# Values and first norms of an attention-style block made group by group, with the 2 MB weight reloads on ScalarE's DMA queue

### What is the reference?

```python
SHIFTS = (-32, -16, -4, -1, 1, 4, 16, 32)          # 9 gates: no shift, and these
def attn(x, gate_W, value_W, gamma, beta):          # x: [4, 8192, 1024]
    v = einsum('bld,ed->ble', x, value_W)
    stacked = stack([v] + [roll(v, -s, axis=1) for s in SHIFTS], axis=2)
    gates = sigmoid(einsum('bld,ed->ble', x, gate_W)).reshape(B, L, 9, D)
    out = sum(stacked * gates, axis=2)
    return layernorm(out) * gamma + beta
def ffn(x, w1, conv_w, conv_b, w2):                 # 1024 -> 4096 -> 1024
    h = bit_linear(x, w1)                           # w scaled by its mean |w|, rounded to -1, 0, 1
    h = silu(depthwise_conv1d(h) + conv_b)          # 3 taps along the tokens
    return bit_linear(h, w2)
x = x + layernorm(attn(layernorm(x), gate_W, value_W, gamma, beta))
x = x + layernorm(ffn(layernorm(x), w1, conv_w, conv_b, w2))
```

### Which lines change?

- The value weights become one more unit at the head of each group: 10 value tiles before the first group's gates, and 8, 8 and 7 at the head of the others. A step is now a value step or a gate step, and there are 330 ticks before the feed-forward stage.
- The first norms of the later tiles are made during the gate steps of the group before, one in 8 ticks, stored to DRAM in bf16 and read back with a transposing DMA.
- The gate and value weights have two buffers where they had three. The 2 MB reloads from bf16 copies are issued on ScalarE's queue, where SyncE's queue had them.
- The values are evicted into the three buffers of the gates (`gr`), and stored from there; a buffer is used again three steps later.
- The feed-forward weights pass through four `wf` buffers where there were two; the first pass starts at tick 24 and takes a chunk every second tick, where it started at tick 81 and took one in each.

```diff
-V_ORDER = list(range(8, NT)) + list(range(8)) + [HALO]
+V_ORDER = [HALO] + list(range(NT))
 NV = len(V_ORDER)
+NSTART = 10
...
 GROUPS = [list(range(8)) + [HALO]] + [list(range(8 * g, 8 * g + 8)) for g in range(1, 4)]
+V_POS = [list(range(NSTART))] + [[8 * g + 2 + i for i in range(8) if 8 * g + 2 + i < NV] for g in range(1, 4)]
+NU = 10 * len(GROUPS)
...
 for _g, _tiles in enumerate(GROUPS):
+    USTART.append(len(STEPS))
+    for _k in V_POS[_g]:
+        V_STEP[_k] = len(STEPS)
+        STEPS.append(("v", _k))
     for _j in range(NJ):
-        GSTART.append(len(STEPS))
+        USTART.append(len(STEPS))
         for _i, _t in enumerate(_tiles):
-            STEPS.append((_g, _j, _i, _t, _q0 + _i))
...
-CSTART = [GSTART[NJ * s[0] + NJ - 1] + 2 + SPACE * s[2] for s in (STEPS[n] for n in LAST)]
+LAST = [max(n for n in range(NG) if STEPS[G_NUM[n]][5] == q) for q in range(NQ)]
+
+CSTART = [G_STEP[STEPS[G_NUM[n]][1], NJ - 1, 0] + 2 + SPACE * STEPS[G_NUM[n]][3] for n in LAST]
...
+LN_AT = {}
+for _g in range(1, 4):
+    for _i, _k in enumerate(V_POS[_g]):
+        LN_AT[USTART[10 * (_g - 1)] + (12 if _g == 1 else 6) + 8 * _i] = _k
...
-T_ABS = 81
-T_TOT = T_ABS + NW + 3
+NWF = 4
+T_ABS = 24
+T_TOT = T_ABS + 2 * NW + 3
 T_QUANT = T_TOT + 6
...
-    gate_t, gate_off = alloc("gate_t", [128, 3, DC, D], BF16)
+    wf, wf_off = alloc("wf", [128, NWF, D], F32)
+    gate_t, gate_off = alloc("gate_t", [128, 2, DC, D], BF16)
     x1T, x1_off = alloc("x1T", [128, 9, DC, 128], BF16)
-    wjunk, _ = alloc("wjunk", [128, D], BF16)
     wq8, _ = alloc("wq8", [128, 2, D], F8)
-    wf, wf_off = alloc("wf", [128, 2, D], F32)
+    top[0] += 2048
+    xv, xv_off = alloc("xv", [128, D], F32)
+    x1b, _ = alloc("x1b", [128, D], BF16)
+    hx, _ = alloc("hx", [128, DC, 2], BF16)
...
-                load_v(n)
-            for tick in range(F0 + FT + TAIL):
+            for tick in range(5, F0 + FT + TAIL):
                 load_v(tick + 5)
 
-                for gi in range(NJ, 4 * NJ):
-                    if tick == GSTART[gi - 2] + 1:
-                        if gi - 3 < NJ:
-                            E.wait_ge(s_gst[gi % 3], 16 * ((gi - 3) // 3 + 1))
-                        if gi < 2 * NJ:
-                            E.wait_ge(s_gst[(gi - NJ) % 3], 16 * ((gi - NJ) // 3 + 1))
-                        E.wait_ge(s_mm, PAIR_V + GSTART[gi - 2])
-                        E.dma_start(out=gate_t[:, gi % 3], in_=gw_d[gi % NJ]).then_inc(s_gld[gi % 3], 16)
-
-                n = tick - 2
-                if 0 <= n < NG:
-                    g, j, i, _, _ = STEPS[n]
-                    if j == NJ - 1 and g < 3 and i < 8:
-                        if g == 0 and i == 0:
-                            for s in range(9):
-                                E.wait_ge(s_xtst[s], 16 * len([k for k in range(24) if x1_slot(k) == s]))
-                        E.wait_ge(s_mm, PAIR_V + n + 1)
-                        E.dma_start(out=x1T[:, i], in_=x1_d[GROUPS[g + 1][i]]).then_inc(s_x1g[i], 16)
+                k = LN_AT.get(tick + 3)
+                if k is not None:
+                    if k > NSTART:
+                        E.wait_ge(s_x1b, k)
+                    E.dma_start(out=xv[:], in_=token_rows(x_d, V_ORDER[k], 0)).then_inc(s_xv, 16)
+
+                for g in range(1, 4):
+                    for i, k in enumerate(V_POS[g]):
+                        if tick == G_STEP[g - 1, NJ - 1, i] + 2:
+                            E.wait_ge(s_mm, G_STEP[g - 1, NJ - 1, i] + 1)
+                            E.wait_ge(s_x1s, 16 * (k - NSTART + 1))
+                            E.dma_start_transpose(out=x1T[:, x1_slot(k)], in_=x1_d[V_ORDER[k]]).then_inc(s_x1t[x1_slot(k)], 16)
...
-                c = tick - (T_ABS - 2)
-                if 0 <= c < NW:
-                    if c >= 2:
-                        E.wait_ge(s_wab, c - 1)
-                    E.dma_start(out=wf[:, c % 2, :], in_=w_chunk(c)).then_inc(s_wld[c % 2], 16)
-                c, odd = divmod(tick - (T_QUANT - 3), 2)
+                c, odd = divmod(tick - (T_ABS - 7), 2)
                 if 0 <= c < NW and not odd:
-                    if c >= 2:
-                        E.wait_ge(s_wq8, c - 1)
+                    if c >= NWF:
+                        E.wait_ge(s_wab, c - NWF + 1)
+                    E.dma_start(out=wf[:, c % NWF, :], in_=w_chunk(c)).then_inc(s_wld[c % NWF], 16)
+                c, odd = divmod(tick - (T_QUANT - 5), 2)
+                if 0 <= c < NW and not odd:
+                    if c >= NWF:
+                        E.wait_ge(s_wq8, c - NWF + 1)
                     else:
-                        E.wait_ge(s_wab, NW)
-                    E.dma_start(out=wf[:, c % 2, :], in_=w_chunk(c)).then_inc(s_wld[c % 2], 16)
+                        E.wait_ge(s_wab, NW - NWF + c + 1)
+                    E.dma_start(out=wf[:, c % NWF, :], in_=w_chunk(c)).then_inc(s_wld[c % NWF], 16)
...
+                for u in range(2, 10):
+                    if tick == max(USTART[u - 1] + 1, 5):
+                        E.wait_ge(s_mm, USTART[u - 1])
+                        E.wait_ge(s_gst[u % 2], 16 * (u // 2))
+                        E.dma_start(out=gate_t[:, u % 2], in_=gate_d[u - 1]).then_inc(s_gsw[u % 2], 16)
...
+                    E.dma_start(out=v_d[r:r + hi - lo, :], in_=gr[lo:hi, s % 3, :]).then_inc(s_vst[s % 3], 16)
...
-                if tick < NG:
-                    n = tick
-                    P = tile_p(STEPS[n][3])
-                    u = 2 * ((PAIR_V + n) % 4)
-                    E.wait_ge(s_mm, PAIR_V + n + 1)
-                    if n >= 3:
-                        E.wait_ge(s_prod, n - 2)
+                if tick < NS:
+                    s = tick
+                    u = 2 * (s % 4)
+                    E.wait_ge(s_mm, s + 1)
+                    if s >= 3:
+
+                        if STEPS[s - 3][0] == "v":
+                            E.wait_ge(s_vst[s % 3], vst_done(STEPS[s - 3][1])[s % 3][1])
+                        else:
+                            E.wait_ge(s_prod, STEPS[s - 3][6] + 1)
+                    if STEPS[s][0] == "v":
+                        E.activation(gr[:, s % 3, :], ps[:, u:u + 2, :], AF.Copy).then_inc(s_ev, 1)
                     else:
-                        E.wait_ge(s_x1t[x1_slot(NV - 3 + n)], 16 * ((NV - 3 + n) // 9 + 1))
-                    E.activation(gr[0:P, n % 3, :], ps[0:P, u:u + 2, :], AF.Sigmoid).then_inc(s_ev, 1)
...
+                if 1 <= tick <= NS and STEPS[tick - 1][0] == "v":
+                    store_v(tick - 1)
+
+                for u in range(10):
+                    if tick == USTART[u] + 3:
+                        if u:
+                            E.wait_ge(s_gsw[u % 2], 16 * ((u + 1) // 2))
+                        else:
+                            for k in range(4):
+                                E.wait_ge(s_val[k], 16)
+                        E.dma_start(out=gw_d[u - 1] if u else vw_d, in_=gate_t[:, u % 2]).then_inc(s_gst[u % 2], 16)
+
+                for u in range(10, NU):
+                    if tick == USTART[u - 1] + 1:
+                        E.wait_ge(s_mm, USTART[u - 1])
+                        if u < 12:
+                            E.wait_ge(s_gst[u % 2], 16 * 5)
+                        E.wait_ge(s_gst[(u % 10) % 2], 16 * ((u % 10) // 2 + 1))
+                        E.dma_start(out=gate_t[:, u % 2], in_=vw_d if u % 10 == 0 else gw_d[u % 10 - 1]).then_inc(s_gld[u % 2], 16)
+
+                k = LN_AT.get(tick - 3)
+                if k is not None:
+                    E.wait_ge(s_x1b, k + 1)
+                    E.dma_start(out=x1_d[V_ORDER[k]], in_=x1b[:]).then_inc(s_x1s, 16)
...
-                c = tick - T_ABS
-                if 0 <= c < NW:
-                    E.wait_ge(s_wld[c % 2], 16 * (c // 2 + 1))
-                    if c:
-                        E.wait_ge(s_wab, c)
-                    E.activation(wjunk[:], wf[:, c % 2, :], AF.Abs, accum_out=wpart[:, c:c + 1]).then_inc(s_wab, 1)
+                c, odd = divmod(tick - T_ABS, 2)
+                if 0 <= c < NW and not odd:
+                    E.wait_ge(s_wld[c % NWF], wld_done(c, False))
+                    E.activation(wf[:, c % NWF, :], wf[:, c % NWF, :], AF.Abs, accum_out=wpart[:, c:c + 1]).then_inc(s_wab, 1)
```

More of the change, by code:

```diff
@@ L195, in semaphores @@
         return [semaphore(f"{n}{i}") for i in range(k)]
[L198 to L202, removed]
+    s_const, s_kpad, s_m2l, s_xv, s_x1s, s_gmb = (semaphore(n) for n in ("const", "kpad", "m2l", "xv", "x1s", "gmb"))
+    s_val, s_xld, s_x1t, s_vst = semaphores("val", 4), semaphores("xld", 6), semaphores("x1t", 9), semaphores("vst", 3)
+    s_vld, s_gld, s_gst, s_gsw = semaphores("vld", 6), semaphores("gld", 2), semaphores("gst", 2), semaphores("gsw", 2)
+    s_wld, s_wst, s_xt = semaphores("wld", NWF), semaphores("wst", 2), semaphores("xt", 2)
     s_x2st, s_kst, s_m1l, s_k3w = semaphores("x2st", NACC), semaphores("kst", 2), semaphores("m1l", 2), semaphores("k3w", 2)
```

(167 more changed lines are left out.)

145 lines of the change are left out of this document (70 added, 75 removed).

### What does the profiler show before the change?

The page is one execution under the profiler, slowest core; times in us unless marked ns, Lnnn a source line. Parts: engine busy times, 40 slices in busy tenths (PEclk is TensorE's granted clock), DMA queues, the critical chain, the costliest instruction groups (busy, mean ns, idle before and its releaser), DMA issues.

```text
span 2418.3 us, 34545 instructions; the slowest of 8 cores (2405.0 to 2418.3 us)
## 1 busy us (share of the span) xinstructions
PE 2128.5 (88%) x10242; PEld 1002.8 (41%) x10242; DVE 1725.5 (71%) x2523; ACT 1002.6 (41%) x1360; POOL 409.1 (17%) x789
## 2 busy tenths in 40 slices
PE   0989999998887998898988866599999999999998
PEld 0334444443333433343433322255555555555553
DVE  1542555667775888876887788977987887887773
ACT  0223223255654444444444354444444444444430
POOL 1110000013232223302233123101101010000111
PEclk9999999999998999998999978899999999999999
DMA  9997877798886766777667712011111112101112
GB/s 189 297 275 183 214 202 200 250 295 300 273 292 223 264 235 217 255 265 252 245 224 251 227 63 70 31 49 49 49 36 49 51 34 67 49 27 53 36 53 70
DMA packets 186742, 390.90 MB, mean 162 GB/s; under 512 B 82840, under 2 KB 91288, under 8 KB 180412
## 3 DMA queue, kind: packets, MB, share of 16 engines
q1 hardware_dynamic: 152092, 283.53, 37.9%
q10 hardware_dynamic: 32592, 84.20, 9.2%
q0 software_dynamic: 1872, 20.97, 5.4%
HBM read 308.03 MB, written 84.18 MB: 162 GB/s over the span
## 4 chain that ended last, share of the span: by engine, by line
PE 36%; DVE 18%; issue 16%; POOL 8%; DMA 8%; SPq 6%; ACT 6%; DVEq 1%; ACTq 1%; POOLq 0%
PE ps L888 16%; PE ps L941 10%; PE ps L903 8%; DMA wf<-w_prep 7%; SPq L278 5%; DVE cv L558 3%; DVE hs L708 3%; DVE acc L552 2%; ACT gr L758 2%; DVE st L494 2%; POOL c_t L443 1%; ACT sq L823 1%; DVE cv L543 1%; ACT cv L772 1%; DVE mt L668 1%
## 5 line engine op out<-in xcount | busy, mean ns | idle before, releaser
L888 PE MATMUL ps<-gate_t,x1T 128*128 128x512 bf16 x4752 | 1065.1, 386 | 97.4 <-ACT gr L758 88.5
L888 PEld LDWEIGHTS ps<-gate_t,x1T 128*128 128x128 bf16 x4752 | 464.9, 99 | 697.0 <-issue 168.5
L903 PE MATMUL ps<-k3w,m_t 128*128 128x386 bf16 (+1 forms) x2816 | 527.1, 333 | 88.0 <-DVE cv L558 87.8
L941 PE MATMUL ps<-m_t,hs 128*128 128x512 fp8e4 x2048 | 489.3, 379 | 0.0
L758 ACT ACTIVATE gr<-ps 128x1024 bf16<-128x1024 f32 (+1 forms) x297 | 299.5, 1015 | 337.7 <-PE ps L888 257.5
L903 PEld LDWEIGHTS ps<-k3w,m_t 128*128 128x128 fp8e4 x2816 | 276.0, 100 | 329.9 <-issue 149.6
L538 DVE TENSOR_TENSOR pr<-gr,vr 128x1024 bf16<-128x1024 bf16 (+1 forms) x264 | 181.5, 687 | 303.2 <-ACT gr L758 294.3
L772 ACT ACTIVATE cv<-ps,cw_s 128x384 f32<-128x384 f32 (+1 forms) x352 | 200.5, 570 | 429.3 <-PE ps L903 400.4
L543 DVE SCALAR_TENSOR_TENSOR cv<-ps,cw_s,cv 128x384 f32<-128x384 f32 (+1 forms) x352 | 211.2, 600 | 160.7 <-ACT cv L772 160.5
L552 DVE TENSOR_TENSOR acc<-acc,pr 128x1024 f32<-128x1024 f32 (+1 forms) x264 | 321.4, 1218 | 0.0
L941 PEld LDWEIGHTS ps<-m_t,hs 128*128 128x128 bf16 x2048 | 200.0, 98 | 205.5
(11 more groups left out here) (81 smaller groups left out, 1236.2 us busy)
## 6 DMA issues: line engine op xcount, KB each, us to landing
vr<-v_dram SPq DMA_DIRECT2D x288, 256.0 KB, 6.0
wf<-w_prep SPq DMA_DIRECT2D x128, 512.0 KB, 5.1
gate_t<-gw_dram SPq DMA_DIRECT2D x27, 2048.0 KB, 10.4
gate_t<-gate_prep POOLq DMA_DIRECT2D x9, 2048.0 KB, 18.6
gw_dram<-gate_t ACTq DMA_DIRECT2D x9, 2048.0 KB, 11.4
acc<-x_tm SPq DMA_DIRECT2D x32, 512.0 KB, 8.1
xt<-x_tm SPq DMA_DIRECT2D x32, 512.0 KB, 6.5
x_dram<-acc ACTq DMA_DIRECT2D x32, 512.0 KB, 5.9
```

Of the source, the lines that this page charges most:

```text
L888: mm = E.matmul(ps[0:P, u + h, :], stationary(t, i, kc), gate_t[:, gi % 3, kc, 512 * h:512 * h + 512], start=(kc == 0), stop=(kc == DC - 1))
L903: mm = E.matmul(ps[:, 4 + f % 3, 0:w], m1_t[:, hc, 128 * kc:128 * kc + 128], k3w[p % 2][:, kc, 0:w], start=(kc == 0), stop=(kc == DC - 1))
L941: mm = E.matmul(ps[:, u + h, :], hs[p % 3][:, kc, 128 * tt:128 * tt + 128], m2_t[:, kc, 512 * h:512 * h + 512], start=(kc == 0), stop=(kc ...
```

### How fast was the old version?

| | before |
|---|---|
| time, median of 3 runs | 2423.6 us (2418.16 to 2441.88) |
| time of the profiled execution | 2420.07 us |
| span of its slowest core | 2418.3 us |
| first matmul of the value stage starts | 58.64 us |
| first matmul of the gate stage starts | about 199 us |
| first matmul of the feed-forward stage starts | 1373.25 us |
| PE busy, share of the span | 88% |
| DVE busy, share of the span | 71% |
| ACT busy, share of the span | 41% |

### What happened to the run time?

The edit hardly moved the run time (-0.43%).

| | before | after |
|---|---|---|
| time, median of 20 runs of each | 2421.6 us | 2415.4 us |
| ratio of the times, 95% interval | | 0.9957 (0.9939 to 0.9976) |
| core 4: span | 2405.0 us | 2397.6 us |
| core 4: first matmul of the value steps | 57.71 us | 43.88 us |
| core 4: first matmul of the feed-forward stage | 1360.62 us | 1352.58 us |

The kernel became 0.43% faster, some 10 us, where 58 us were forecast.

What follows compares the result with a forecast made beforehand. TensorE was taken to set the pace until the feed-forward stage at 1373 us, its idle time being the target. The terms -70 - 11 + 13 + 10 = -58 us gave 2365 us, range 2320 to 2420.

Steps and rivals of the forecast that it cites:

- ScalarE's waits for chunks of feed-forward weights: Gate stage: four buffers and a slower first pass take most of these waits away, saving 70 of TensorE's 97.4 us idle.
- The start hardly changes: Value stage before the first matmul, 58.6 us of TensorE idle: the change leaves this nearly as it was.
- The gaps between value tiles: Value stage: of 16.5 us lost between tiles, 11 us saved, as 23 of 33 tiles move to where transposes are early.
- The waits on value stores: Value steps: ScalarE waits for stores to free buffers, 13 us over 23 steps; 2 MB reloads ahead of stores, 10 us more.
- The rival: Value steps: every store stands behind a reload, 23 steps lose some 120 us, about 2465 us in all; slower given 0.09.

### Why was the prediction wrong?

**The main cause.** The change was forecast to take 58 us off, 70 of them by ending ScalarE's waits for chunks of feed-forward weights, and took 10 off. The waits did end: some 210 us of them became 16. But they were mostly slack. With the weight passes alone put into the kernel before (and three chunk buffers for the four of the whole change), the time fell by 24 us: group 1 shortened from 306 to 274.5 us on core 4, and groups 2 and 3 took 294 and 288.6 us for 290 and 289.6, though 140 us of waits for chunks had gone from them. The rest of the change, the regrouping, then gave back about 14 of these 24 us (3 to 24 by the intervals).

**The step that failed** was to take the last wait ahead of an eviction as the cost of that wait, and so to put 70 us on the waits for chunks; by the weight passes alone this term measures 24 us. ScalarE works in order, and under the wait for a chunk lay others that ended only a little earlier: for VectorE's products, and for GpSimd's scalars in the norm chains. They grew from 116 to 219 us in groups 2 and 3 when the chunks came early.

What holds the pace there is a loop through three engines, and no engine is full in it. With the weight passes alone, one tile's chain of norms follows the last after 30.69 to 30.70 us in eight of fourteen cases in groups 2 and 3 on core 4. In these 7 ticks TensorE needs 7 x 3.48 = 24.4 us (81 steps without a gap took 282 us), and VectorE is busy 25.7. (The durations of VectorE's instructions add up to 28.5 us, but in an unbroken row each starts about 0.08 us before the one ahead of it ends, so the sum counts too much.) One turn of the loop, on core 4 of that run:

```profile
856.26 0.69 DVE L542 TENSOR_TENSOR pr<-gr,vr 128x1024 bf16<-128x1024 bf16 x1 [4.26 <-ACT gr L762]
...
873.88 1.16 DVE L621 TENSOR_REDUCE c_mx<-sq 128x1 f32<-128x1024 f32 x1
...
883.02 0.21 POOL L455 TENSOR_SCALAR c_scm<-c_t 128x1 f32<-128x1 f32 x1 [0.16 <-POOL c_bm L451]
...
883.33 1.24 ACT L825 ACTIVATE sq<-acc,c_bm,c_am 128x1024 f32<-128x1024 f32 x1 [7.56 <-POOL c_scm L455]
...
886.96 0.69 DVE L542 TENSOR_TENSOR pr<-gr,vr 128x1024 bf16<-128x1024 bf16 x1 [4.26 <-ACT gr L762]
```

From a product that it had to wait for, VectorE works 18.8 us with hardly a gap, up to the maximum of the tile (875.04 us); GpSimd's scalars follow in 8.2 us (883.23); ScalarE, in order, stands until they come, makes two passes over the tile and only then the eviction that VectorE's next product waits for, 3.7 us. That is 30.7 us. A chunk that comes earlier shortens none of the three. The kernel after shows the same distance from chain to chain in group 3, here by two lines of VectorE's timeline on core 4:

```profile
1125.85 0.20 DVE L539 BATCH_NORM_AGGREGATE mv_c<-st 128x2 f32<-128x12 f32 x1
...
1156.55 0.20 DVE L539 BATCH_NORM_AGGREGATE mv_c<-st 128x2 f32<-128x12 f32 x1
```

In group 2 after, where first norms come on top, VectorE is nearer to full, 27.69 us of 30.05 in one such distance on core 4 (width, then busy us of PE, PEld, DVE, ACT and POOL):

```profile
805.68:835.73 30.05, 25.34 (x108) 10.95 (x109) 27.69 (x41) 14.39 (x14) 10.48 (x16) 0.94 0.86 262
```

The loop is read from the traces, and two runs touch a part of it each. With the clamp of the weights left out, 43.5 us of VectorE's instructions, the kernel after became 18 us faster, and group 2 took 305.7 us for 317.9. With ScalarE's scaling step of the chains one tick later, group 1 shortened by about 10 us and group 2 did not. How the remaining loss in groups 1 to 3 divides between VectorE's work and the round trips through GpSimd stays open.

The Trainium skill, in Perfetto Trace Analysis under Optimization Strategy, says that the most-contended engine can change from one regime of a kernel to the next, and that gaps are to be read within a regime. The trace agrees on the regimes: before, TensorE lost 1.7 us in group 0, almost without chains of norms, and 30.6 to 43.9 us in each group with them. But no other engine is full there in its place.

**A cost that was not in the sum** is group 0's. It ran without a gap before (1.7 us idle in 282) and lost 26.3 us after, while its DMA share rose from 0.78 to 0.98 and a load of shifted values landed after 20.5 us for 5.8. The early weight pass, 512 KB in every second tick beside 4 MB gate matrices, does not do this by itself: put in alone, it raised the share to 0.95, and group 0 lost 0.2 us. It takes the first norms besides, which load 512 KB and store 256 KB in every 8 ticks; whether the gate weights' two buffers in place of three have a part in it was not tested. Two runs show that the DMA engines are what is short there, not lead time. With the tile loads for first norms issued six ticks ahead in place of three, VectorE's waits for them fell from 96.7 to 2.8 us, those for shifted values rose from 31.5 to 124.8, and the time stayed (0.9976 of before, 0.9929 to 1.0023). With the weight pass moved out of group 0, its 81 gate steps took 282 to 306 us on the eight cores for 308 to 323; the whole time fell by 7 us, which is within the noise.

The Trainium skill, in DMA: Bandwidth & Descriptors under Issuing engines are not separate DMA queues, says that DMAs issued by different engines run on the same 16 DMA engines and interleave. The trace agrees: on ScalarE's queue a 2 MB reload lands in 11.0 us, where it took 10.4 on SyncE's.

**"The start hardly changes"** was wrong on the good side. With one gate matrix for two loaded ahead, the first matmul came 13.8 us earlier on core 4 (43.9 us for 57.7). Moving that one load in the kernel before, to behind the tenth tile's norm, gave the earlier first matmul too, but 14 us more time: it then held a later transposing DMA, for 9 to 48 us by core. What the earlier start alone is worth stays open.

**The gaps between value tiles** were forecast at 11 us saved, and went from 15.3 to 6.3 us, 9 saved. **The waits on value stores** were forecast at 23 us for TensorE, 10 of them for stores behind 2 MB reloads; they are there, 35.9 us on ScalarE, but TensorE's value steps show no wait for ScalarE. **The rival**, that every store stands behind a reload, did not come: a store lands in 7.0 us, where it took 7.3 before.

So the outcome is, on core 4 and in TensorE's idle time: 28.9 us won at the start and in the value steps, 24.6 lost to full DMA engines in group 0, and 5.5 won in the other three groups. With the weight passes alone these three groups had lost 72 us; in the kernel after they lost 102, and 26 of these 30 us more lie in group 1, where the weight passes had won 26.

### What carries over to other kernels?

A wait that ends last in an engine's list is worth only the distance to the wait under it. Before pricing it, take one period of the repeated work and compare its length with the busy time of every engine in it (the busy time, not the sum of the durations). Where an engine is full, its work is the cost; where none is, follow the waits round until they come back to the engine where they began, and count only what shortens that loop. Work moved forward into a stretch without gaps is free only while that stretch's scarce thing lasts, here the DMA engines: the weight pass alone fitted into group 0, with the first norms beside it it did not. Put in one part of a change alone: the weight passes of this one gave more than twice the gain of the whole.

### What did the runs show of the hardware?

- A transposing DMA can be stuck at its issue: the first one before held SyncE's queue from 12.82 to 52.12 us on core 4, while three 2 MB matrices were being loaded from f32 at the start. With the third of these loads moved to behind the tenth tile's norm, the first transposing DMA was held 24 to 28 us on the eight cores for 38 to 40, and another, issued about 60 to 65 us in, for 9 to 48 us.
- GpSimd's chain of six dependent operations on one number per partition, from the maximum to the scalars that ScalarE waits for, took 7.0 us (876.25 to 883.23 us on core 4, with the weight passes alone), the time of two gate steps on TensorE.
- The cores do not always agree on a stretch of the same work. From the first product of group 0 to that of group 1 all eight took 265.0 to 267.1 us before, and 265.9 to 269.4 with the weight passes alone, at a DMA share of 0.95 on core 4. The kernel after, which has eight value steps more in this stretch, took 349.8 to 355.9 us on cores 4 to 7, and with the weight pass moved out of group 0 the eight cores took 314 to 351. What parts them is not shown; the slowest core sets the time, so a part of the others' gain is lost.
- The granted clock was 1.00 in group 0 before, its upper level of 2.4 GHz throughout, where TensorE stood 1.7 us, and 0.96 on the mean after, between its two levels, where it stood 26.3 us: PE's busy time for the same 81 steps was 280.3 and 288.8 us.
